# Attention kernel: stores of the sums spread over three steps, the product of a turn placed inside a projection, V split in one tile

## The edit

The stores of the sums are issued as one in the second step of a turn, two in the third and one in the fourth, instead of four in the second. The product of a turn stands after two of the four blocks of the projection instead of ahead of it. V is split in whole, in one contiguous tile `vt`, and its planes are then copied to their columns; the wait for the product that used the old planes stands after the splitting. The columns of ones come first. The semaphores of the fp16 splitting are one for even and one for odd steps.

```diff
-            def store_o(at, k):
+            def store_o(at, k, pieces=(0, 1, 2, 3)):
...
-                for h in range(2):
+                for h, q in ((n // 2, n % 2) for n in pieces):
                     b = 2 * bp + h
-                    for q in range(2):
-                        sp.dma_start(o_dram[...], o_sb[64 * h:64 * h + 64, q, :]).then_inc(o_stored, 16)
+                    sp.dma_start(o_dram[...], o_sb[64 * h:64 * h + 64, q, :]).then_inc(o_stored, 16)
...
-                elif k % NS == 1 and at.live(k - 6):
-                    store_o(at, k - 6)
+                elif k % NS and at.live(k - k % NS - 5):
+                    store_o(at, k - k % NS - 5, ((), (0,), (1, 2), (3,))[k % NS])
...
-                    nc.gpsimd.tensor_copy(pw[:, s, 0, 0], pf[:, 2 * (k % 2)]).then_inc(hi_done[0], 1)
-                    hold(pool, passed, hi_done[0], at.parts(k - 4))
+                    nc.gpsimd.tensor_copy(pw[:, s, 0, 0], pf[:, 2 * odd]).then_inc(hi_done[0][odd], 1)
+                    hold(pool, passed, hi_done[0][odd], n)
...
             def planes(at, k):
-                first = 8 * (at.turn(k) - SPLIT_FROM // NS)
+                first = 5 * (at.turn(k) - SPLIT_FROM // NS)
                 hold(pool, passed, v_loaded, 16 * (at.turn(k) + 1))
+                left = v_it[:, (k // NS) % 2].rearrange("p n d -> p (n d)")
+                for n in range(3):
+                    nc.gpsimd.tensor_copy(vt[:, n, :], left).then_inc(v_step, 1)
+                    hold(pool, passed, v_step, first + 2 * n + 1)
+                    if n < 2:
+                        nc.gpsimd.tensor_tensor(left, left, vt[:, n, :], ALU.subtract).then_inc(v_step, 1)
+                        hold(pool, passed, v_step, first + 2 * n + 2)
                 hold(pool, passed, av_done, at.step(k))
-                for n, at_col in enumerate((0, NV, NV + 2 * HD)):
-                    for b in range(2):
-                        lo = at_col + HD * b
-                        ins = nc.gpsimd.tensor_copy(kept[:, b, :, :, :, lo:lo + HD], left[:, b])
...
-                            nc.gpsimd.tensor_tensor(left[:, b], left[:, b], kept[:, b, :, :, :, lo:lo + HD],
-                                                    ALU.subtract).then_inc(v_step, 1)
+                for b in range(2):
+                    for n in range(3):
+                        ins = nc.gpsimd.tensor_copy(kept[:, b, n, :, :, :, HD * b:HD * b + HD], planes_of[:, b, n])
+                        if n == 2:
+                            ins.then_inc(vx_ready, 2)
...
             def project(at, k):
                 for c in range(KD):
+                    if c == 2 and k % NS == 0 and at.live(k - 2 * NS):
+                        turn(at, k - 2 * NS)
                     if c == KD - 1 and at.live(k - 1):
                         row_scores(at, k - 1, 1)
...
             def body(at, k):
-                if k % NS == 0 and at.live(k - 2 * NS):
-                    turn(at, k - 2 * NS)
                 project(at, k)
```

More of the change, by code:

```diff
@@ L41 @@
 ROWS = 32
-NV, NL = 2 * HD + 2, 6 * HD + 2
+NV, NL = 2 + 2 * HD, 2 + 6 * HD
 SHIFT = 46.0
@@ L645, in attention @@
         vb = sb(ctx, "vb", [128, NS, 4, PH, NL], BF16)
+        vt = sb(ctx, "vt", [128, 3, 4 * PH * NS * HD], BF16)
         content = [c[64:128, :].rearrange("p (i n) -> p i n", i=4) for c in (kc, kx)]
@@ L674, in attention @@
         exp_done = sem("exp_done")
-        hi_done = [sem(f"hi_done{kt}") for kt in range(2)]
-        lo_done = [sem(f"lo_done{kt}") for kt in range(2)]
+        hi_done = [[sem(f"hi_done{kt}{odd}") for odd in range(2)] for kt in range(2)]
+        lo_done = [[sem(f"lo_done{kt}{odd}") for odd in range(2)] for kt in range(2)]
         v_step = sem("v_step")
@@ L702, in split, with pairs @@
                 return k < 0 if self.last else k >= SPLIT_FROM or not self.first
-            def parts(self, k):
-                return self.step(k) - SPLIT_FROM + 1
+            def pairs(self, k):
+                return self.g * (STEPS // 2) + (k - SPLIT_FROM) // 2 + 1
         def groups(eng, body, head, tail):
@@ L786, in store_o @@
                 hold(sp, passed, o_evac, at.turn(k) + 1)
-                for h in range(2):
+                for h, q in ((n // 2, n % 2) for n in pieces):
                     b = 2 * bp + h
-                    for q in range(2):
-                        sp.dma_start(o_dram[bass.ds(g, 1), :, q, :, b * S:(b + 1) * S].rearrange("a e p n -> (a e) p n"),
-                                     o_sb[64 * h:64 * h + 64, q, :]).then_inc(o_stored, 16)
+                    sp.dma_start(o_dram[bass.ds(g, 1), :, q, :, b * S:(b + 1) * S].rearrange("a e p n -> (a e) p n"),
+                                 o_sb[64 * h:64 * h + 64, q, :]).then_inc(o_stored, 16)
             def stage_w(g, s, ready):
@@ L843, in body @@
                             if at.split(k - 5):
-                                hold(pool, passed, lo_done[0], at.parts(k - 5))
+                                hold(pool, passed, lo_done[0][1], at.pairs(k - 5))
                             else:
@@ L858, in body @@
                 if at.live(k - 4) and at.split(k - 4):
+                    odd, n = k % 2, at.pairs(k - 4)
                     hold(pool, passed, exp_done, 2 * u - 7)
                     hold(pool, passed, av_done, u - 7)
-                    nc.gpsimd.tensor_copy(pw[:, s, 0, 0], pf[:, 2 * (k % 2)]).then_inc(hi_done[0], 1)
-                    hold(pool, passed, hi_done[0], at.parts(k - 4))
-                    nc.gpsimd.tensor_tensor(pw[:, s, 0, 1], pf[:, 2 * (k % 2)], pw[:, s, 0, 0],
-                                            ALU.subtract).then_inc(lo_done[0], 1)
+                    nc.gpsimd.tensor_copy(pw[:, s, 0, 0], pf[:, 2 * odd]).then_inc(hi_done[0][odd], 1)
+                    hold(pool, passed, hi_done[0][odd], n)
+                    nc.gpsimd.tensor_tensor(pw[:, s, 0, 1], pf[:, 2 * odd], pw[:, s, 0, 0],
+                                            ALU.subtract).then_inc(lo_done[0][odd], 1)
                 if k in (13, 14, 15) and not at.last:
@@ L880, in whole @@
                      for t in range(2)]
-                lo = HD * (s % 2)
+                lo = 2 + HD * (s % 2)
                 nc.gpsimd.tensor_copy(va0[:, s, :, :, lo:lo + HD], v[0])
@@ L885, in planes @@
             def planes(at, k):
-                first = 8 * (at.turn(k) - SPLIT_FROM // NS)
+                first = 5 * (at.turn(k) - SPLIT_FROM // NS)
                 hold(pool, passed, v_loaded, 16 * (at.turn(k) + 1))
-                hold(pool, passed, av_done, at.step(k))
-                left = v_it[:, (k // NS) % 2].rearrange("p n (e a b r) -> p b a n e r", e=PH, a=2, b=2)
-                kept = vb[:, :, :, :, :].rearrange("p (a b) n e c -> p b a n e c", b=2)
-                for n, at_col in enumerate((0, NV, NV + 2 * HD)):
-                    for b in range(2):
-                        lo = at_col + HD * b
-                        ins = nc.gpsimd.tensor_copy(kept[:, b, :, :, :, lo:lo + HD], left[:, b])
[L897 to L901, removed]
-                            nc.gpsimd.tensor_tensor(left[:, b], left[:, b], kept[:, b, :, :, :, lo:lo + HD],
-                                                    ALU.subtract).then_inc(v_step, 1)
-                        hold(pool, passed, v_step, first + 4 * n + 4)
+                left = v_it[:, (k // NS) % 2].rearrange("p n d -> p (n d)")
[5 more added lines that the diff above has]
+                        hold(pool, passed, v_step, first + 2 * n + 2)
+                hold(pool, passed, av_done, at.step(k))
+                planes_of = vt[:, :, :].rearrange("p l (n e a b r) -> p b l a n e r", e=PH, a=2, b=2, r=HD)
+                kept = vb[:, :, :, :, 2:NL].rearrange("p (a b) n e (l c) -> p b l a n e c", b=2, l=3)
+                for b in range(2):
[3 more added lines that the diff above has]
+                            ins.then_inc(vx_ready, 2)
             def copies(parity, t):
@@ L923, in gpsimd @@
                 for s in range(NS):
-                    one = 2 * HD + s % 2
+                    one = s % 2
                     nc.gpsimd.memset(t[:, s, :, :, one:one + 1], 1.0).then_inc(vx_filled, 1)
@@ L1003, in exponentials @@
                     if not at.first or k >= SPLIT_FROM + 2:
-                        act.wait_ge(lo_done[kt], at.parts(k) - 2)
+                        act.wait_ge(lo_done[kt][k % 2], at.pairs(k) - 1)
                 else:
@@ L1015, in rounded @@
                 act.wait_ge(av_done, v - 3)
+                odd = k % 2
                 act.wait_ge(exp_done, 2 * v + 2)
-                nc.scalar.activation(pw[:, k % NS, 1, 0], pf[:, 2 * (k % 2) + 1], ACT.Copy).then_inc(hi_done[1], 1)
+                nc.scalar.activation(pw[:, k % NS, 1, 0], pf[:, 2 * odd + 1], ACT.Copy).then_inc(hi_done[1][odd], 1)
             def refill(g, s):
@@ L1056, in body @@
                 if at.live(k - 4) and at.split(k - 4):
-                    dve.wait_ge(hi_done[1], at.parts(k - 4))
```

(14 more changed lines are left out.)

## The computation

```python
xn = layernorm(x)                                   # x: 8 x 256 x 512
q_c, k_c, v_c = up-projections of xn @ Wq_down, xn @ Wkv_down   # 128 heads of 4
q_r = (xn @ Wq_rope).reshape(b, s, 128, 64)
k_r = xn @ Wk_rope                                  # shared by all heads
scores = (einsum(q_c, k_c) + einsum(q_r, k_r)) / sqrt(68)
attn   = softmax(scores) ;  out = einsum('bhqk,bkhd->bqhd', attn, v_c)
s = out.reshape(b, s, 512) @ Wo
g = silu(ffn(xn))                                   # low-rank and tiled weights
x + s * g
```

## Where the time went without the edit

| | before |
|---|---|
| time, median of 3 runs | 2241.81 us (2239.14 to 2242.08) |
| profiled execution: its own time, its span | 2252.72 us, 2250.9 us |
| PE, DVE, ACT, POOL busy | 87%, 68%, 57%, 56% of the span |
| mean granted TensorE clock | 0.951 |
| one turn, from product to product (1013.65 to 1044.70 us) | 31.05 us |
| projection matmuls into `pj`, mean of one | 391 to 407 ns |
| chain that ended last | PE 32%, SyncE's queue 26%, DMA 16%, issue 11%, DVE 7% |
| of it: stores of the sums (L790) | 7% |

### Its profile

How to read it: one execution, slowest core, us unless ns; L and a number is a source line. 1 busy time by engine, 2 the same in 40 slices (tenths; PEclk the granted TensorE clock), 3 DMA queues, 4 the chain that set the end, 5 groups by cost and what they waited for, 6 DMA issues and landing times.

```text
span 2250.9 us, 41573 instructions
## 1 busy us (share of the span) xinstructions
PE 1950.1 (87%) x12538; PEld 1540.9 (68%) x12538; DVE 1530.1 (68%) x1626; ACT 1286.1 (57%) x1768; POOL 1258.3 (56%) x1412
## 2 busy tenths in 40 slices
PE   8898888888888888888888888888888888877898
PEld 7776766676666766676766766776666676665666
DVE  8566676766676676676766766676677766565665
ACT  6556566656566665656566656566566656544222
POOL 5226566656566565657565656566566656203452
PEclk9999999999999999999999999999999999998999
DMA  8634444434444343434344444344443444454541
GB/s 255 185 80 99 85 97 82 91 81 90 92 90 88 74 99 80 103 78 96 79 88 90 93 87 84 85 84 97 86 97 81 92 84 90 106 127 143 153 145 66
DMA packets 186536, 225.23 MB, mean 100 GB/s; under 512 B 59710, under 2 KB 113758, under 8 KB 186462
## 3 DMA queue, kind: packets, MB, share of 16 engines
q1 hardware_dynamic: 186438, 224.57, 43.3%
q10 hardware_dynamic: 48, 0.03, 0.0%
HBM read 61.26 MB, written 35.65 MB: 43 GB/s over the span
## 4 chain that ended last, share of the span: by engine, by line
PE 32%; SPq 26%; DMA 16%; issue 11%; DVE 7%; ACT 2%; POOL 2%; DVEq 0%; ACTq 0%; POOLq 0%
PE ob L1156 9%; PE pj L1156 8%; DMA slot<-kx 7%; SPq L790 7%; DMA slot<-kc 7%; PE ob L1090 6%; PE sx L1137 6%; SPq L739 5%; SPq L735 4%; DVE slot L1044 4%; SPq L733 3%; DVE pw L1058 2%; DMA x_raw_h<-o_scratch 2%; SPq L758 2%; SPq L764 1%
## 5 line engine op out<-in xcount | busy, mean ns | idle before, releaser
L1036 DVE TENSOR_REDUCE mx<-sx 128x4 fp32r<-128x1024 f32 x512 | 627.2, 1225 | 588.9 <-PE sx L1137 583.2
L1137 PE MATMUL sx<-k,slot 88*128 88x256 f32 x2048 | 357.1, 298 | 214.3 <-DMA slot<-kc 80.3
L1137 PEld LDWEIGHTS sx<-k,slot 88*128 88x128 f32 x2048 | 314.1, 197 | 320.4 <-issue 171.9
L863 POOL TENSOR_TENSOR pw<-pf,pw 128x1024 f16<-128x1024 f32 x232 | 497.3, 2144 | 43.1 <-POOL pw L861 42.9
L861 POOL CAST pw<-pf 128x1024 f16<-128x1024 f32 x232 | 240.7, 1038 | 492.8 <-PE ob L1090 398.4
L1010 ACT ACTIVATE pf<-st 128x1024 f32<-128x1024 f32 x464 | 445.7, 1010 | 2.8
L1124 PE MATMUL st<-slot,k 128*128 128x512 f32 x1024 | 408.5, 399 | 1.9 <-issue 1.9
L1124 PE MATMUL st<-slot,krlh 128*128 128x512 f32 x1024 | 402.1, 393 | 0.0
L954 ACT ACTIVATE slot<-ob 64x512 fp32r<-64x512 f32 x256 | 152.1, 594 | 432.5 <-PE ob L1156 429.4
L1058 DVE TENSOR_TENSOR pw<-pf,pw 128x1024 f16<-128x1024 f32 x232 | 326.4, 1407 | 1.8
L954 ACT ACTIVATE slot<-pj 64x512 fp32r<-64x512 f32 x256 | 151.9, 593 | 252.4 <-PE pj L1156 249.3
(11 more groups left out here) (245 smaller groups left out, 2572.3 us busy)
## 6 DMA issues: line engine op xcount, KB each, us to landing
slot<-slot SPq DMA_DIRECT2D x256, 256.0 KB, 3.1
k<-kc SPq DMA_DIRECT2D x256, 128.0 KB
w_stage<-in_Wq_rope SPq DMA_DIRECT2D x64, 256.0 KB, 4.4
o_scratch<-o_sb SPq DMA_DIRECT2D x256, 64.0 KB
c_scratch<-stage SPq DMA_DIRECT2D x32, 256.0 KB, 3.1
c_in<-c_scratch SPq DMA_DIRECT2D x128, 64.0 KB, 1.9
k<-kc SPq DMA_DIRECT2D x128, 48.0 KB
k<-kx SPq DMA_DIRECT2D x128, 48.0 KB
```

The lines of the kernel that those rows point to most:

```text
L863: nc.gpsimd.tensor_tensor(pw[:, s, 0, 1], pf[:, 2 * (k % 2)], pw[:, s, 0, 0], ALU.subtract).then_inc(lo_done[0], 1)
L1036: nc.vector.tensor_reduce(mx[:, p, lo:lo + 4], sx[:, :, :].rearrange("p a (b k) -> p (a b) k", b=2), axis=AX.X, op=ALU.max).then_inc(red_d ...
L1137: last = nc.tensor.matmul(sx[:, h, qt * S:(qt + 1) * S], slot1[0:KC, s, half, h, qt * 128:qt * 128 + 128], k1[0:KC, s, h, :], start=True, ...
```

## Forecast, written ahead of the run

TensorE was taken to set the attention stage's pace, 31.05 us a turn. At most 3.8 us a turn, 240 us over 64 turns, could go; two thirds, about 160 us, gave 2080 us, 2010 to 2180 eight times in ten.

## On the chip

The edit saved 6.6% of the run time.

The changed kernel takes 2096.66 us (median of 4, 2096.29 to 2101.9) against 2241.94 us for the kernel before on the same chip: a ratio of 0.9344, with a 95% interval of 0.9297 to 0.939. That is 145 us, or 6.5%.

A forecast was written before the change was run, and what follows sets the result against it.

The forecast's parts named there:

- That step: Third step's row scores: their 1.87 us wait for content was expected to vanish or shrink to a few tenths.
- the slow stretch behind it: Matmuls after the third step's content wait: 0.63 us each against 0.39, about 1.7 us with the row scores, would go.
- the load's landing had to shrink: Third step's content load: its start gains only about 0.5 us, so the rest must come from its 5.18 us landing.
- the 192 KB ahead of it: Third step's load: with 192 KB fewer ahead it lands sooner; the load before, without stores ahead, takes some 3.3 us.
- the product's wait for VectorE: Start of a turn's product: 0.90 us wait for VectorE to empty the bank, covered behind half a projection.
- can't go below 6.4 us: Steps three and four, 8.5 and 7.2 us: row scores and maxima pass each other on in 6.38 us a step.
- 3.8 was called the most: Whole turn in the attention stage: at most 3.8 us comes off, 240 us over 64 turns.
- only two thirds of the most that could come off would be kept: All turns: about 160 us of the possible 240 us is gained, as loads of weights still share the queues.
- V's planes and the split semaphores were off the path: V's splitting and its semaphores: no effect on the time, as GpSimd is idle 7.5 us before each turn's product.

## Afterwards

### Why the prediction was right, and where a step was wrong

The prediction was 2080 us, and the measured time is 2096.7: the kernel is 145 us faster where 160 was forecast.

The main cause is the place of the stores. Each turn (eight heads with one pair of the batch) has four steps, and the four stores of the sums stood right ahead of the load of the third step's content. With the stores in three steps and nothing else changed the kernel takes 2097.6 us, all of the gain. The row scores of a turn's third step had waited for their content; such waits came to 147 us in all, and with the change to 13 us. That step was right, and so was the slow stretch behind it: 294 projection matmuls took over 0.55 us before, 9 after. In one turn before, the granted clock was 0.50 of the full 2.4 GHz, the level of 1.2 GHz, from 1036.0 to 1039.4 us, right behind a wait for content of 1.87 us. From 500 to 1000 us of the span it was 0.96 in the mean before and 1.00 after.

That the load's landing had to shrink, as its start could gain only half a microsecond, was right. The start moved from 0.68 to 0.09 us behind the scores, and the copy of the queries right behind the load lands in 3.0 us in place of 5.4. That the 192 KB ahead of it were the reason was wrong. With 192 KB put back ahead of the load in one transfer, the second and third turn of a group of four stayed at 27.2 and 27.1 us. With four transfers of 64 KB they came to 27.8 and 27.7 without any wait for content: the load started later than before the change, 0.97 us behind the scores, and the copy still landed in 3.0 us. The real stores flow at 49 GB/s on about two engines of 16, for some 6 us, and the load's packets pass among them. That this is the reason is read from the packets and was not tested alone.

That the product's wait for VectorE would be covered was right: 51.8 us before, 5.8 us after. What it is worth was mis-sized. Forecast was 0.9 us a turn, about 58 us. Moved alone the product gains 104 us, since the waits for content shrink too (to 100 us in all) and most of the slow stretch goes (24 slow projections are left); on top of the stores it gains 23 us (2097.6 to 2074.7).

That a step, bound by row scores and maxima, can't go below 6.4 us was right as a pace, not as a floor: in one turn of the kernel after two steps take 6.54 and 5.99 us (row scores at 1007.34, 1013.88 and 1019.87), and VectorE has 28% of the chain. The second and third turn of a group went from 30.6 to 27.2 us, 3.4 us where 3.8 was called the most. The 3.8 came from a fourth turn that lasted 31.05 us; fourth turns take 29.1 us now.

That only two thirds of the most that could come off would be kept was right in size and wrong in reason. I put it to loads of weights in the queues. The first and fourth turn of a group, which load weights, have hardly any wait for content now. They are longer, 28.7 and 29.1 us, because the maxima come late: TensorE waits 3.2 and 3.4 us for them, and 1.9 and 2.0 in the second and third turn. VectorE's fp16 remainder takes longer beside GpSimd there: a mean of 1.67, 1.44, 1.44 and 2.03 us in the four turns, where it took 1.42, 1.41, 1.38 and 1.42 before. VectorE and GpSimd in a first turn after:

```profile
1093.09 3.00 DVE L1061 TENSOR_TENSOR pw<-pf,pw 128x1024 f16<-128x1024 f32 x1
```

```profile
1092.86 2.15 POOL L864 TENSOR_TENSOR pw<-pf,pw 128x1024 f16<-128x1024 f32 x1 [0.18 <-POOL pw L862]
1095.33 1.79 POOL L912 CAST kx<-kx 64x512 fp32r<-64x512 f32 x2 [0.33 <-POOL pw L864]
```

The subtraction takes 1.23 us where it is not held up and 3.00 us here, ending 1.08 us after GpSimd's own of 2.15 us, while the reduction over the maxima, which reads PSUM, stays at 1.22 to 1.23. The Trainium skill's page "SBUF — State Buffer", section "SBUF: two separate sides", says that a VectorE instruction with two inputs in SBUF and a GpSimd instruction that reads SBUF exclude each other on a shared pair of ports; the trace agrees in that this kind of instruction grows, while VectorE's subtractions with one input in PSUM stay at 0.69 us.

That V's planes and the split semaphores were off the path was wrong. GpSimd did idle 7.5 us ahead of the product of the turn read (3.5 to 9.4 us in nearly all others). But with the stores and the product moved and V's planes and the semaphores left as they were, the kernel takes 2074.7 us, 22 us less than with the whole change. With the whole change VectorE is 19 us busier with the same number of instructions, 0.32 to 0.37 us in each turn, and the turns are longer by as much. So it seems that work which was off the path as GpSimd's time was on it as VectorE's; the split of V and the semaphores were not tried apart.

### What to carry to other kernels

Before a queue's traffic is judged by its bytes, look at the rate while it runs alone: here 49 GB/s with a tenth of the engines busy pointed to transfers on few engines, and the load issued right behind them landed late. Two fixes that end the same slow stretch need not add up (here 148 and 104 us each alone, 172 us together), so measure them together and each alone. When a wait is taken away, ask which engine comes next, and whether work on another engine lengthens that one's instructions.

### What was not expected of the hardware

A store of 64 KB in rows of 1 KB, with its end laid out as two blocks of 32 rows, went out at 46 to 51 GB/s where it ran alone; transfers of the same size in 64 rows reached about 80 packets of 1 KB in half a microsecond. Waits of TensorE of 1.87 and 2.10 us were followed by five to seven matmuls of 0.63 us in the kernel before. There 42 of 56 waits for content of over 1 us had slow projections behind them, and a wait of 2.98 us could have none. With the product moved alone it was 4 of 50; these waits are shorter, 1.33 us in the median where it was 1.9 before. What makes the difference was not tested.
